# A four-layer decoder on one core: the two batches staggered from the filtered attention's end into the experts

## The edit

`LayerNorm` is cut into functions for one half of one step (`center`, `square`, `deviate`, `root`, `take`, `invert`, `spread`, `scale`), and `alternate` lets the halves of two norms take turns. At the end of the filtered attention, batch 1's spectrum, batch 0's feed-forward and the three norms are put in an interleaved order on each engine; the half of the experts' norm that belongs to batch 0 runs there too, and the half of batch 1 runs between the first up projections of layer 3's experts. Layer 2's experts get the first half of their norm inside the cross attention before them. In both expert stages the first two experts are projected for batch 0 and then for batch 1, and the gates are transposed after unit 14 and spread after unit 15.

```diff
+    def alternate(self, first, second):
+        n = first["turns"][0]
+        first["turns"], first["before"] = [n, n + 2], [n - 1, n]
+        second["turns"], second["before"] = [n + 1, n + 3], [n + 1, n + 3]
...
+    def half_done(self, u, i):
+        return self.out_ready, u["turns"][i] + 1
...
+    def center(self, pe, u, i):
+        c, k, r = self.c, u["chunk"], u["rows"]
+        self.wait_source(pe, u, i)
+        c.mm(c.bank[u["banks"][i]][0:r, 0:k], c.const("center128" if r == P else "center96", r),
+             u["src"][0:r, i * k:(i + 1) * k]).then_inc(self.centered_ready, 1)
+    def deviate(self, pe, u, i):
+        c, k, r, w = self.c, u["chunk"], u["rows"], self.width(u)
+        mean = c.const("mean128" if r == P else "mean96", r)[:, 0:1]
+        pe.wait_ge(self.squares_ready, u["turns"][i] + 1)
+        for g in range(self.tiles(u)):
+            at = i * k + g * w
+            last = c.mm(c.bank[u["deviations"][i]][0:w, g:g + 1], self.squares[0:r, at:at + w], mean)
+        last.then_inc(self.var_ready, 1)
+    def spread(self, pe, u, i):
+        c, r, w = self.c, u["rows"], self.width(u)
+        pe.wait_ge(self.rstd_ready, u["turns"][i] + 1)
+        pe.wait_ge(self.centered_taken, u["turns"][i] + 1)
+        for g in range(self.tiles(u)):
+            last = c.mm(c.bank[u["banks"][i]][0:r, g * w:g * w + w],
+                        self.rstd[0:w, i, g:g + 1].broadcast_to([w, r]), c.const("ident")[0:w, 0:w])
+        last.then_inc(self.rstd_spread, 1)
...
+    def prime(self):
+        self.c.nc.scalar.activation(self.table_primer[:], self.c.const("eps"), ACT.Sqrt)
+    def square(self, act, u, i):
+        c, k, r = self.c, u["chunk"], u["rows"]
+        act.wait_ge(self.centered_ready, u["turns"][i] + 1)
+        c.nc.scalar.activation(self.squares[0:r, i * k:(i + 1) * k], c.bank[u["banks"][i]][0:r, 0:k],
+                               ACT.Square).then_inc(self.squares_ready, 1)
+    def root(self, act, u, i):
+        c, w, tiles = self.c, self.width(u), self.tiles(u)
+        act.wait_ge(self.var_ready, u["turns"][i] + 1)
+        c.nc.scalar.activation(self.rstd[0:w, i, 0:tiles], c.bank[u["deviations"][i]][0:w, 0:tiles], ACT.Sqrt,
+                               bias=c.const("eps_squared" if u["twice"] else "eps", w),
+                               scale=1.0 + EPS if u["twice"] else 1.0).then_inc(self.std_ready, 1)
...
+    def take(self, dve, u, i):
+        c, k, r = self.c, u["chunk"], u["rows"]
+        self.wait_source(dve, u, i)
+        dve.wait_ge(self.squares_ready, u["turns"][i] + 1)
+        c.nc.vector.tensor_copy(self.centered[0:r, i * k:(i + 1) * k],
+                                c.bank[u["banks"][i]][0:r, 0:k]).then_inc(self.centered_taken, 1)
+    def invert(self, dve, u, i):
+        c = self.c
+        rstd = self.rstd[0:self.width(u), i, 0:self.tiles(u)]
+        dve.wait_ge(self.std_ready, u["turns"][i] + 1)
+        last = c.nc.vector.reciprocal(rstd, rstd)
+        if u["mask"] is not None:
+            c.dve_then(dve, last)
+            last = c.nc.vector.tensor_tensor(rstd, rstd, u["mask"][:, i * TT:(i + 1) * TT], ALU.mult)
+        last.then_inc(self.rstd_ready, 1)
+    def scale(self, dve, u, i):
+        c, k, r = self.c, u["chunk"], u["rows"]
+        cut = slice(i * k, (i + 1) * k)
+        dve.wait_ge(self.rstd_spread, u["turns"][i] + 1)
+        dve.wait_ge(self.centered_taken, u["turns"][i] + 1)
+        last = c.nc.vector.tensor_tensor(u["dst"][0:r, cut], self.centered[0:r, cut], c.bank[u["banks"][i]][0:r, 0:k],
+                                         ALU.mult)
+        if u["gain"] is not None:
+            c.dve_then(dve, last)
+            last = c.nc.vector.tensor_scalar(u["dst"][0:r, cut], u["dst"][0:r, cut], u["gain"], u["bias"],
+                                             ALU.mult, ALU.add)
+        last.then_inc(self.out_ready, 1)
...
         weigh(self.QUADS - 1)
+        if self.then_norm:
+            self.ln.center(pe, self.then_norm, 0)
         turn_sums(1, 1)
+        if self.then_norm:
+            self.ln.deviate(pe, self.then_norm, 0)
         spread(1)
...
+        if self.then_norm:
+            self.ln.square(act, self.then_norm, 0)
+            self.ln.prime()
+            self.ln.root(act, self.then_norm, 0)
...
         invert(1, 1)
+        if self.then_norm:
+            self.ln.take(dve, self.then_norm, 0)
         finish(1)
...
-    def __init__(self, c, ln, index, s, kind, tiles, weights, out_scale):
+    def __init__(self, c, ln, index, s, kind, tiles, weights, out_scale, follows=None, begun=False):
...
         self.gated = kind == "silu"
-        self.norm = ln.use(c.x, c.h, (c.x_ready, 2 * index + 2))
+        self.begun = begun or follows
+        self.norm = ln.use(c.x, c.h, (c.x_ready, 2 * index + 2), banks=(5, 1) if begun else (0, 1),
+                           deviations=(6, 7) if begun else (2, 7) if follows else (2, 3))
+        if follows:
+            ln.alternate(follows, self.norm)
+        first = [(e, i) for i in range(B) for e in range(self.EARLY)] if self.begun else []
+        self.passes = first + [(e, i) for e in range(self.EARLY if self.begun else 0, E) for i in range(B)]
...
     def place(self, k):
-        return k // self.per, k % self.per // self.tiles, k % self.tiles
+        return *self.passes[k // self.tiles], k % self.tiles
...
+        def logits(i):
+            pe.wait_ge(*self.ln.half_done(self.norm, i))
+            for t in range(i * TT, (i + 1) * TT):
+                last = c.mm(c.bank[6][:, t * E:(t + 1) * E], c.h[:, t * P:(t + 1) * P], c.par(self.s, "router"))
+            if i == 1:
+                last.then_inc(self.logits_ready, 1)
...
         turned, first_spread = (7, 9) if self.gated else (11, 13)
+        if self.begun:
+            turned, first_spread = early - 2, early - 1
+        if not self.begun:
+            self.ln.tensor(pe, self.norm)
+            logits(0)
+            logits(1)
+        elif self.follows:
+            logits(0)
+            self.ln.spread(pe, self.follows, 1)
+        else:
+            self.ln.center(pe, self.norm, 1)
+            self.ln.spread(pe, self.norm, 0)
+            self.ln.deviate(pe, self.norm, 1)
+            logits(0)
         for k in range(early):
             upward(k)
+            if self.follows and k == 1:
+                self.ln.center(pe, self.norm, 1)
+            if self.follows and k == 2:
+                self.ln.deviate(pe, self.norm, 1)
+            if self.follows and k == 3:
+                self.ln.spread(pe, self.norm, 1)
+            if self.follows and k == 5:
+                logits(1)
+            if self.begun and not self.follows and k == 0:
+                self.ln.spread(pe, self.norm, 1)
+            if self.begun and not self.follows and k == 1:
+                logits(1)
             if k == turned:
                 turn_gates()
...
             first(act)
-        self.ln.scalar(act, self.norm)
-        for i in range(self.exps):
-            act.wait_ge(self.shifted, self.exps_before + i + 1)
-            c.nc.scalar.activation(c.router[:, 1, :, :], c.router[:, 1, :, :], ACT.Exp,
-                                   scale=-1.0 if self.s == "l2f" else 1.0).then_inc(self.exp_ready, 1)
         func = {"silu": ACT.Silu, "gelu": ACT.Gelu, "relu": ACT.Relu}[self.kind]
...
+        if not self.begun:
+            self.ln.scalar(act, self.norm)
+            weigh_experts()
+            c.nc.scalar.activation(self.ln.table_primer[:], c.const("eps"), func)
+        elif not self.follows:
+            self.ln.square(act, self.norm, 1)
+            self.ln.root(act, self.norm, 1)
+            c.act_then(act, c.nc.scalar.activation(self.ln.table_primer[:], c.const("eps"), func))
         for k in range(self.n):
+            if self.follows and k == 2:
+                self.ln.square(act, self.norm, 1)
+            if self.follows and k == 3:
+                self.ln.root(act, self.norm, 1)
+            if self.follows and k == 6:
+                weigh_experts()
+            if self.begun and not self.follows and k == self.banks:
+                weigh_experts()
+                c.nc.scalar.activation(self.ln.table_primer[:], c.const("eps"), func)
             e, i, m = self.place(k)
...
         c, v, of = self.c, self.c.nc.vector, self.units_before
-        self.ln.vector(dve, self.norm)
+        if self.follows:
+            self.ln.take(dve, self.norm, 1)
+            self.ln.invert(dve, self.norm, 1)
+            self.ln.scale(dve, self.norm, 1)
+        elif self.begun:
+            self.ln.invert(dve, self.norm, 0)
+            self.ln.scale(dve, self.norm, 0)
+            self.ln.take(dve, self.norm, 1)
+            self.ln.invert(dve, self.norm, 1)
+            self.ln.scale(dve, self.norm, 1)
+        else:
...
-    CT, FILM_IN, TURNED, SPECTRUM, FILTERED, FILM_OUT = (7, 0), ((6, 7), (1, 3)), (2, 0), ((6, 7), (4, 5)), (2, 1), ((6, 7), (4, 5))
...
         c = self.c
         for m in range(8):
```

(205 more changed lines are left out.)

43 lines of the change are left out of this document (14 added, 29 removed).

## What the kernel has to compute

```python
_layernorm(x) = (x - mean(x)) / sqrt(var(x) + 1e-5)          # over the 128 channels

# x: 2 batches x 512 tokens x 128 channels, float32; 4 layers of (attn, xattn, ffn)
...
x = x + _L2_xattn_ref(_layernorm(x, axis=-1), ctx_768, ...)
x = x + _L2_ffn_ref(_layernorm(x, axis=-1), centroids, W1, b1, W2, b2)
...
x = x + _L3_xattn_ref(_layernorm(x, axis=-1), ctx_768, ...)
x = x + _L3_ffn_ref(_layernorm(x, axis=-1), W1, b1, W2, b2, Wg, bg)

def _L3_xattn_ref(x_text, x_vision, ...):            # the filtered attention
    ...                                              # top-32 attention gives c_t
    x = layernorm(x_text, g_norm_in, b_norm_in)
    scale_in, shift_in = jnp.split(c_t @ W_film_in + b_film_in, 2, axis=-1)
    x = x * (1.0 + mod_gate * scale_in) + mod_gate * shift_in
    y = s4d(x, ...)                                  # a long convolution, by way of spectra
    scale_out, shift_out = jnp.split(c_t @ W_film_out + b_film_out, 2, axis=-1)
    y = y * (1.0 + mod_gate * scale_out) + mod_gate * shift_out
    xt = x_text + y
    h = layernorm(xt, g_ffn, b_ffn)
    h = jax.nn.gelu(h @ W1 + b1, approximate=False) @ W2 + b2
    xt = xt + h
    return layernorm(xt, g_norm_out, b_norm_out)

def _L3_ffn_ref(x, W1, b1, W2, b2, Wg, bg):          # 8 experts, top 2
    gate_scores = jax.nn.softmax(jnp.einsum('btc,ce->bte', x, Wg) + bg, axis=-1)
    h = jax.nn.relu(jnp.einsum('btc,ech->bteh', x, W1) + b1)
    expert_out = jnp.einsum('bteh,ehc->btec', h, W2) + b2
    topk_scores, topk_idx = jax.lax.top_k(gate_scores, TOP_K)
    top_probs = jax.nn.softmax(topk_scores, axis=-1)
    sel = jnp.take_along_axis(expert_out, topk_idx[..., None], axis=2)
    return jnp.sum(sel * top_probs[..., None], axis=2)
```

## The kernel as it stood

| | us |
| --- | --- |
| median of 3 runs | 1370.9 (1364.93 to 1372.46) |
| the profiled execution | 1371.78, span 1370.0 |
| TensorE busy | 1286.9 (94% of the span) |
| VectorE busy | 697.7 (51%) |
| ScalarE busy | 529.3 (39%) |
| mean granted TensorE clock | 0.944 of full speed |

### One profiled run, no edit

How to read it: one execution, slowest core, us unless ns; L and a number is a source line. 1 busy time by engine, 2 the same in 40 slices (tenths; PEclk the granted TensorE clock), 3 DMA queues, 4 the chain that set the end, 5 groups by cost and what they waited for, 6 DMA issues and landing times.

```text
span 1370.0 us, 19005 instructions
## 1 busy us (share of the span) xinstructions
PE 1286.9 (94%) x6986; PEld 717.3 (52%) x7006; DVE 697.7 (51%) x1913; ACT 529.3 (39%) x1228; POOL 259.0 (19%) x338
## 2 busy tenths in 40 slices
PE   7999999958999999999999888999999899889999
PEld 4764444447744444556456644444555477555443
DVE  5744333334556433577567554633567487335433
ACT  3454222224335222256246325433345456234233
POOL 0115000150102200000000102499623423000000
PEclk9999999969979999999999969999889989997999
DMA  7000100100000110100000000010210001000100
GB/s 284 1 1 19 51 23 23 50 1 2 3 0 1 33 33 17 47 1 1 1 1 2 1 1 1 20 42 16 82 43 2 1 1 55 0 0 1 46 31 15
DMA packets 8266, 32.65 MB, mean 24 GB/s; under 512 B 1296, under 2 KB 2416, under 8 KB 7536
## 3 DMA queue, kind: packets, MB, share of 16 engines
q1 hardware_dynamic: 8176, 31.46, 6.4%
HBM read 30.67 MB, written 0.52 MB: 23 GB/s over the span
## 4 chain that ended last, share of the span: by engine, by line
PE 89%; DVE 7%; ACT 2%; issue 1%; POOL 1%; DMA 0%; POOLq 0%; SPq 0%; DVEq 0%; ACTq 0%
PE bank L212 82%; PE bank L621 3%; DVE arena L1230 1%; PE bank L1784 1%; PE bank L648 1%; DVE arena L3286 1%; PE bank L804 0%; PE bank L1093 0%; DVE arena L1933 0%; PE bank L2124 0%; DMA early_params<-in_params_l0a 0%; ACT hidden L2242 0%; PE bank L1816 0%; DVE arena L447 0%; DVE peaks L3275 0%
## 5 line engine op out<-in xcount | busy, mean ns | idle before, releaser
L2701 DVE TENSOR_TENSOR arena<-arena,bank 128x512 f32<-128x512 f32 (+1 forms) x240 | 160.6, 686 | 286.5 <-PE bank L212 168.0
L212 PE MATMUL bank<-arena 128*32 128x16 f32 (+14 forms) x1972 | 251.0, 419 | 23.6 <-DVE arena L1933 4.7
L212 PE MATMUL bank<-h,expert_weights 128*128 128x512 f32 (+1 forms) x536 | 264.5, 599 | 0.0
L212 PE MATMUL bank<-arena,expert_weights 128*128 128x512 f32 (+1 forms) x480 | 237.8, 593 | 0.8
L212 PEld LDWEIGHTS bank<-arena 32*128 32x128 f32 (+5 forms) x1972 | 146.7, 193 | 90.5 <-issue 31.6
L212 PEld LDWEIGHTS bank<-h,expert_weights 128*128 128x128 f32 (+1 forms) x536 | 101.0, 190 | 125.3 <-issue 122.3
L212 PEld LDWEIGHTS bank<-arena,expert_weights 128*128 128x128 f32 (+1 forms) x480 | 91.0, 190 | 109.3 <-issue 95.2
L2590 ACT ACTIVATE arena<-bank 128x512 f32<-128x512 f32 (+1 forms) x112 | 66.8, 597 | 198.1 <-PE bank L212 198.1
L212 PE MATMUL bank<-scaled_h,expert_weights 128*128 128x512 f32 x168 | 85.8, 592 | 0.0
L2590 ACT ACTIVATE arena<-bank,params_l3f 128x512 f32<-128x512 f32 x64 | 44.0, 687 | 71.0 <-PE bank L212 71.0
L2590 ACT ACTIVATE arena<-bank,params_l2f 128x512 f32<-128x512 f32 x64 | 43.5, 687 | 66.1 <-PE bank L212 66.0
(11 more groups left out here) (358 smaller groups left out, 1826.1 us busy)
## 6 DMA issues: line engine op xcount, KB each, us to landing
expert_weights<-in_l0f_experts SPq DMA_DIRECT2D x8, 768.0 KB, 4.4
expert_weights<-in_l1f_experts SPq DMA_DIRECT2D x8, 544.0 KB, 4.0
expert_weights<-in_l2f_experts SPq DMA_DIRECT2D x8, 512.0 KB, 3.5
early_params<-in_dft SPq DMA_DIRECT2D x2, 2048.0 KB, 10.6
expert_weights<-in_l3f_experts SPq DMA_DIRECT2D x8, 512.0 KB, 3.5
early_params<-in_params_l2a SPq DMA_DIRECT2D x1, 2061.5 KB, 10.5
params_l3x<-in_params_l3x SPq DMA_DIRECT2D x1, 1288.5 KB, 13.4
early_params<-in_params_l0x SPq DMA_DIRECT2D x1, 1024.5 KB, 6.9
```

The costliest lines, as they stand in the source:

```text
L212: return self.nc.tensor.matmul(out, lhsT, rhs, start=start, stop=stop, skip_group_check=True)
L2701: v.tensor_tensor(self.slot(k), self.slot(k), other, ALU.mult).then_inc(self.hidden_ready, 1)
```

## Expected

The prediction took TensorE to be bound by waits on chains of norms and the clock granted after them, from the second film projection to layer 3's experts. Terms: -18 + 6 - 4 + 5 = -11 us, giving 1359 us, range 1349 to 1368.

## Timing with the edit

The edit saved 0.77% of the run time.

| | before | after |
| --- | --- | --- |
| median of 20 runs | 1373.43 us (1364.93 to 1380.99) | 1363.6 us (1348.93 to 1369.18) |
| ratio after to before, 95% interval | | 0.9923 [0.9903, 0.9943] |
| the profiled execution's span | 1370.0 us | 1367.4 us |
| mean granted TensorE clock | 0.944 | 0.948 |

The kernel became 0.8% faster, 10.6 us by the ratio (7.8 to 13.3). The two profiled executions lie closer together than the medians: the one of after is the slowest of its 20 (1369.18 us), and the code ahead of the change took 6.9 us longer in it (the cross attention's last write of x starts at 842.7 us before and at 849.6 after). So the traces are compared stretch by stretch, between the same two events in each kernel.

What follows compares the result with a forecast made beforehand.

Steps and rivals of the forecast that it cites:

- 9 were forecast: Layer 3's net gain: about 18 us to win, 6 us left to ordered waits, about 3 us given back for gates.
- 2 were to be won: Layer 2's experts, net: 4 us won by half a norm ahead, 2 us given back for the gates.
- the stretch at 0.71: Between layer 3's filtered attention and experts: 11.6 us at granted clock 0.71, some 2.5 us of busy time lost.
- that at 0.53: Where layer 3's whole experts' norm precedes any up projection: 15.5 us at clock 0.53, 7.3 us lost.
- 8.5 us of idle time: TensorE's winnable idle in layer 3: about 3 us of the first gap, then 3.1 and 2.4 us.
- 6 us of waits in order: Layer 3 gain left unwon, 6 us: engines wait in order for table loads, the widening, the last two half norms.
- 3 us for the gates: Layer 3: copies, spread and first product lie open before the first down projection, costing about 3 us.
- a stretch at 986 us: Taken as the start of layer 2's experts, at clock 0.63, said to lose 5 us of 14.
- half a norm ahead: Layer 2's experts: having half their norm done early should win 4 us.
- the later gates: Gates transposed after unit 14 instead of 11; exposed work before layer 2's first down projection costs 2 us.
- The danger named: Interleaved waits keep the clock near half through tail and first ups, costing some 10 us, about 1377 us; slower 0.07.

Runs made afterwards that it cites:

- the filled kernel: The changed kernel plus two idle matmuls in the wait for x ahead of layer 2's experts' second half norm; ratio to before 0.9922, again 0.9940.
- layer 2's part for itself: The kernel before with only the change's layer 2 part, filtered attention and layer 3's experts as before; ratio 1.0033 [0.9993, 1.0073].
- layer 3's part alone: The change without its layer 2 part, layer 2's experts taking their whole norm after the cross attention; 1365.5 us, ratio 0.9943.

## Looking back

### Why the prediction was right, and where it was wrong

**The forecast of the whole held, in part by luck.** 1359 us (1349 to 1368) and an 11 us gain were forecast (from 1370.9 us that is 1359.9); the kernel took 1363.6 us, 10.6 us less than before by the ratio (interval 7.8 to 13.3). Two misses offset each other: layer 3 gave 12.7 us where 9 were forecast, and layer 2 lost 2.8 us where 2 were to be won. The main cause of the gain is that TensorE runs at or near its full clock through layer 3's three norms and the experts' first up projections. The path from the second film projection to the experts' first down projection fell from 98.3 to 85.6 us, in each of five profiled executions that have the layer 3 part; 9.8 of the 12.7 us are busy time of the same matmuls, the granted clock rising from 0.84 to 0.96. With the order of before and ten idle matmuls written into the waits, the path took 90.3 us: the clock alone brought back 8.0 us net, although these matmuls took TensorE about 9 us (an estimate from their rows) and only 5.7 us of it had been idle. The changed order, which puts the other batch's useful work into the waits, reached 85.6 us.

**The clock's share in layer 3 was sized right.** The prediction read 2.5 us of loss from the stretch at 0.71 and 7.3 us from that at 0.53, together 9.8 us, and the busy time fell by 9.8 us. That they agree to the tenth is chance: the first 10 us of the path before ran at 0.68, which was not counted, and the changed path still has two slices of 10 us at 0.83. The Trainium skill's page "TensorE: Matmul & The Clock Gate", section "Part 1: The HAM clock gate (the "warmup" mystery)", says "the default state is throttled, and activity releases the throttle", with the two levels 1.2 and 2.4 GHz; the traces agree on the two levels: a pair of 128x512 matmuls took 1.12 us, and the same pair for the other batch 2.04 us after a wait.

**The waits in layer 3 were sized too pessimistically.** 8.5 us of idle time were counted and 9 us expected to stay or come back: 6 us of waits in order and 3 us for the gates, which are now transposed after unit 14. TensorE idles 9.4 us on the path before and 6.5 us after, of which the gates hold 1.8 us against 0.4 us before. So the gates cost 1.4 us and not 3. This is why layer 3 gave more than forecast. The largest waits of the changed kernel on that path (engine and line, for whom it waited, us in total, times, longest) are now all under 1 us:

```profile
PE bank L212 <- DVE arena L366: 0.9, 1, 0.9
PE bank L212 <- ACT bent L3292: 0.9, 1, 0.9
PE bank L212 <- DVE arena L3566: 0.9, 2, 0.4
PE bank L212 <- DVE gate_parts_t L2771: 0.8, 1, 0.8
PE bank L2564 <- DVE gate_parts L2765: 0.8, 1, 0.8
```

**Layer 2 was wrong, in its evidence and in its sign.** The prediction took a stretch at 986 us, with a clock of 0.63, for the start of layer 2's experts and let half a norm ahead win 4 us, less 2 us for the later gates. That stretch, which the section on the profile before names as well, belongs to the start of layer 3's self-attention, whose x is written at 972 us; layer 2's experts begin when x is written at 843.4 us. There the change lost time: from that write to the first down projection 26.6 us before, 29.7 us after, and the layer with what follows it 224.2 us before and 226.9 to 227.0 us in each of three profiled executions with the layer 2 part as it is. The step that failed is "half a norm ahead should win 4", as if less work behind x meant less time. The first up projection did come earlier (11.1 us after x before, 6.9 us after), but TensorE now runs out of work 1.55 us before x is there, and the matmuls that follow, norm, logits and the first ups, run at half clock: 0.50 over the first 9.7 us. Two idle matmuls in that wait brought the stretch to 24.0 us at full clock, 2.6 us under before. What half a norm ahead is worth by itself stays open: the stretch before ran at 0.87 and so lost about 3.5 us to the clock (26.6 x 0.13, an estimate), more than these 2.6 us, and no run filled its waits. The later gates cost 0.6 us there (TensorE waits 1.0 us for them instead of 0.4), not 2. ScalarE's additional table loads, 1.28 us each, are in the filled kernel too, so they are not what the 5.7 us between 29.7 and 24.0 were lost to; a wait of 1.0 us for ScalarE is in both. (The Trainium skill's page "ScalarE: Activation LUTs", section "What ACT_TABLE_LOAD costs", has about 1283 ns for the load itself; the trace agrees.)

**The danger named was the right one, in the other layer.** The prediction's strongest way to be slower was that finely interleaved waits keep the clock near half. Layer 3's path rose to 0.96; it was layer 2's that fell, from 0.87 to 0.78.

The sum by the traces is -12.7 + 2.8 = -9.9 us, within the interval of what was measured. What whole executions do not show is layer 2's part for itself: alone it gave a ratio of 1.0033 [0.9993, 1.0073], and layer 3's part alone 0.9943 [0.9913, 0.9973], not better than both together. The filtered attention's search, which lies between them and has the same code in all kernels, took 72.2 to 77.1 us from one execution to another, and the time ahead of layer 2's experts went from 835.6 to 849.6 us: as much as the effect in question, or more.

### What to carry to other kernels

A chain of small dependent steps can cost TensorE twice, first the wait and then half speed for the work behind it: price a wait by the granted clock of the stretch that follows it, not by its length. That clock must be read from the trace, since not every wait lowers it: with layer 2's wait filled, TensorE still waited 1.0 us for ScalarE further on, and the whole stretch ran at 1.00. When an order of work shortens a stage, ask whether it leaves TensorE idle just before the stage's input comes; if it does, other useful work, or even matmuls that compute nothing, belong into that wait (here that shortened the stretch by 5.7 us; over whole executions the gain is not firmly shown). Compare two traces between the same events, with the program's names at both ends, before a stretch is taken for a stage: one wrong landmark here priced a term from the wrong stage.

### What the runs showed of the hardware

After a wait of 1.55 us the granted clock read 0.50 over the next 9.7 us, although TensorE was busy for 9.6 us of them, mostly with small matmuls. Idle matmuls in the wait held it at 1.00, in two executions of two.

The clock of one and the same code differs between executions. The filtered attention's search took 72.2 us at 0.88, 75.0 at 0.79 and 77.1 at 0.78, in kernels whose code is identical there. What sets it was not tried. The spread of the changed kernel's runs, 1349 to 1369 us, goes by and large with the mean granted clock of each: 0.961 and 0.963 for the two fastest, 0.948 for the slowest.
